# Two products of the memory gate made on GpSimd instead of VectorE, and the last gate steps one unit later

**Profiler page.** How to read it: one execution, slowest core, us unless ns; L and a number is a source line. 1 busy time by engine, 2 the same in 40 slices (tenths; PEclk the granted TensorE clock), 3 DMA queues, 4 the chain that set the end, 5 groups by cost and what they waited for, 6 DMA issues and landing times. The chain is left out here.

```text
span 4260.8 us, 74536 instructions
## 1 busy us (share of the span) xinstructions
PE 3490.0 (82%) x19938; PEld 1767.9 (41%) x19938; DVE 2860.9 (67%) x5580; ACT 1910.6 (45%) x3907; POOL 1927.8 (45%) x2024
## 2 busy tenths in 40 slices
PE   4689999999999989899999999999999996205555
PEld 2244444444444444444444444444444442003333
DVE  2567777777767676767676767676767683585542
ACT  2164646464645454545554555555555554001111
POOL 5244545444444444454545453535363621006776
PEclk8799999999999999999999999999999998557777
DMA  3416262626162626262625252525353521103332
GB/s 78 66 41 111 70 111 68 113 66 115 61 117 57 120 58 120 56 123 56 120 61 120 61 115 67 110 72 107 74 105 76 105 69 50 66 30 110 114 109 84
DMA packets 262616, 365.90 MB, mean 86 GB/s; under 512 B 93628, under 2 KB 195628, under 8 KB 249809
## 3 DMA queue, kind: packets, MB, share of 16 engines
q1 hardware_dynamic: 245840, 321.95, 35.4%
q0 software_dynamic: 16384, 39.09, 3.1%
HBM read 219.04 MB, written 151.58 MB: 87 GB/s over the span
## 5 line engine op out<-in xcount | busy, mean ns | idle before, releaser
L1078 DVE TENSOR_REDUCE mx<-MX 128x1 f32<-128x512 f32 (+3 forms) x2432 | 1511.3, 654 | 520.0 <-PE MX L652 299.3
L785 ACT ACTIVATE PR<-ES 128x512 f32<-128x512 f32 (+2 forms) x2688 | 1330.9, 537 | 1098.7 <-PE ES L616 1091.5
L616 PE MATMUL ES<-QS,KS 99*128 99x512 bf16 (+3 forms) x3072 | 967.1, 337 | 103.2 <-ACT PR L785 51.5
L648 PE MATMUL MX<-KS,QS 96*128 96x512 bf16 (+3 forms) x3072 | 913.6, 337 | 131.9 <-DVE mx L1078 131.2
L901 POOL TENSOR_SCALAR_AFFINE_SELECT PR<-PR 128x512 f32<-128x512 f32 x512 | 338.5, 661 | 1259.3 <-ACT PR L785 1257.9
L634 PE MATMUL OB<-PR,VS 128*32 128x512 f32 (+3 forms) x6144 | 691.0, 522 | 29.7 <-POOL PR L901 29.6
L648 PEld LDWEIGHTS MX<-KS,QS 96*128 96x128 bf16 x3072 | 275.1, 99 | 652.6 <-DVE mx L1078 435.6
L616 PEld LDWEIGHTS ES<-QS,KS 99*128 99x128 bf16 x3072 | 290.7, 99 | 435.3 <-ACT PR L785 177.4
L652 PE MATMUL MX<-causal,ident 128*128 128x128 bf16 (+2 forms) x1408 | 348.2, 247 | 0.0
L1408 ACT ACTIVATE gotT<-TP 128x256 f32<-128x256 f32 x128 | 49.1, 383 | 573.1 <-PE TP L1379 573.1
L634 PEld LDWEIGHTS OB<-PR,VS 128*32 128x32 f32 x6144 | 166.8, 147 | 246.2 <-issue 188.4
(11 more groups left out here) (150 smaller groups left out, 4771.3 us busy)
## 6 DMA issues: line engine op xcount, KB each, us to landing
parts_d<-parts SPq DMA_DIRECT2D x64, 768.0 KB, 4.6
QS<-parts_d SPq DMA_DIRECT2D x384, 128.0 KB, 8.1
KS<-parts_d SPq DMA_DIRECT2D x384, 128.0 KB, 8.8
vmem<-vrow SPq DMA_DIRECT2D x128, 256.0 KB, 2.1
xh<-in_x SPq DMA_DIRECT2D x16, 1024.0 KB, 6.2
VS<-vmem SPq DMA_DIRECT2D x64, 256.0 KB, 3.2
xr<-in_x SPq DMA_DIRECT2D x32, 512.0 KB, 3.8
gh<-vmem SPq DMA_DIRECT2D x32, 512.0 KB, 4.7
```

The lines of the kernel that those rows point to most:

```text
L616: mm = nc.tensor.matmul(ES[:, g % 2, w * x:w * x + w], KS[0:AROWS, q, h0 + x, P * j:P * j + P], QS[0:AROWS, q, h0 + x, t0:t0 + w], start=T ...
L648: mm = nc.tensor.matmul(MX[:, MX_BANK[c], w * x:w * x + w], QS[0:SROWS, q, h0 + x, P * i:P * i + P], KS[0:SROWS, q, h0 + x, s0:s0 + w], st ...
L785: nc.scalar.activation(PR[:, n % 3, h0:h0 + nh, 0:w], src, ACT.Exp).then_inc(s_exp, 1)
L1078: nc.vector.tensor_reduce(mx[:, h0:h0 + nh, i, s0 // HALF], MX[:, MX_BANK[c], 0:nh * w].rearrange("p (a b) -> p a b", b=w), AX, ALU.max)\
```

**Starting point.**

- time, median of 3 runs: 4274.51 us
- the profiled execution: its own time: 4262.53 us
- the profiled execution: span from first to last instruction: 4260.8 us
- TensorE matmul (PE) busy: 3490.0 us, 82%
- VectorE (DVE) busy: 2860.9 us, 67%
- ScalarE (ACT) busy: 1910.6 us, 45%
- GpSimd (POOL) busy: 1927.8 us, 45%
- mean granted clock of TensorE: 0.917

**Computes.**

```python
rd_M = jnp.einsum('bhti,bhtij->bhtj', rd, M_all)      # 6 values per head and token
score_M = jnp.sum(rd_M * rd, axis=-1)                  # first product and its sum
score_M2 = jnp.sum(rd_M * rd_M, axis=-1)               # second product and its sum
alpha = jax.nn.sigmoid(iter_mix)
mem_score = (1 - alpha) * score_M + alpha * score_M2
mem_val = x @ memv_w.T + memv_b
gate = jax.nn.sigmoid(x @ memg_w.T + memg_b)
gated = jax.nn.sigmoid(jnp.transpose(mem_score, (0, 2, 1)) * mem_scale) * gate
gated = jnp.mean(gated, axis=-1, keepdims=True)
y = x + (seq_out + gated * mem_val) @ out_w.T + out_b  # 16 batches, 1024 tokens, 16 heads
```

**Modification.** GpSimd gets a function `gate_products`, called at gate step 0 (unit 1): it writes `rd * rL` into wB and then `rd * rd` into rdM itself, and raises the new semaphore `s_gm` after each. VectorE waits for `s_gm` and takes the sums, the second one from rdM. Gate step 2, which ends in the exponential on ScalarE, stands at unit 4 instead of unit 3.

```diff
-GATE = {1: 0, 2: 1, 3: 2, 8: 3, 10: 4}
+GATE = {1: 0, 2: 1, 4: 2, 8: 3, 10: 4}
...
+            def gate_products(b):
+
+                alone.wait_ge(s_um, 16 * (b + 1))
+                alone.wait_ge(s_feat, 8 * (b + 1))
+                nc.gpsimd.tensor_tensor(wBn, rd, rL, ALU.mult).then_inc(s_gm, 1)
+                alone.wait_ge(s_gm, 2 * b + 1)
+                nc.gpsimd.tensor_tensor(rd, rd, rd, ALU.mult).then_inc(s_gm, 1)
+
             def piece(kind, b, k):
+                if kind == "gate" and k == 0:
+                    gate_products(b)
...
-                begin(f"gate{k}", b, (2, 3, 2, 2, 3)[k])
+                begin(f"gate{k}", b, (1, 2, 2, 2, 3)[k])
...
                 if k == 0:
-                    dve.wait_ge(s_um, 16 * (b + 1))
-
-                    dve.wait_ge(s_feat, 8 * (b + 1))
-                    step(nc.vector.tensor_tensor(wBn, rd, rL, ALU.mult))
+                    dve.wait_ge(s_gm, 2 * b + 1)
                     step(nc.vector.tensor_reduce(small[:, 2, :], wBn, AX, ALU.add))
                 if k == 1:
-                    step(nc.vector.tensor_tensor(wBn, rd, rd, ALU.mult))
-                    step(nc.vector.tensor_reduce(small[:, 3, :], wBn, AX, ALU.add))
+                    dve.wait_ge(s_gm, 2 * b + 2)
+                    step(nc.vector.tensor_reduce(small[:, 3, :], rd, AX, ALU.add))
```

More of the change, by code:

```diff
@@ L299, in attention @@
         wBn = wB[:, :, :].rearrange("p i f -> p (i f)").rearrange("p (n k) -> p n k", k=NP6)
+        rd = rdM[:, :, :].rearrange("p i f -> p (i f)").rearrange("p (n k) -> p n k", k=NP6)
         kind4 = [lines[:, k, :].rearrange("p (n c) -> p n c", c=4) for k in range(4)]
@@ L321, in attention @@
         s_carry = sem("s_carry")
+        s_gm = sem("s_gm")
         s_arg = sem("s_arg")
@@ L1182, in gate @@
             def gate(b, k):
-                begin(f"gate{k}", b, (2, 3, 2, 2, 3)[k])
-                rd = rdM[:, :, :].rearrange("p i f -> p (i f)").rearrange("p (n k) -> p n k", k=NP6)
+                begin(f"gate{k}", b, (1, 2, 2, 2, 3)[k])
                 over = lambda t: t.unsqueeze(1).broadcast_to([P, NT, H])
```

**After the run.** About level: a run takes 0.23% more time than it did.

The kernel after takes 4280.55 us, the median of 20 runs (4272.16 to 4291.4), and the kernel before takes 4270.68 us (20 runs). The ratio is 1.0023, with a 95% interval of 1.0015 to 1.0031: 9.9 us slower, inside what the prediction calls "within 0.3%".

What follows compares the result with a forecast made beforehand. VectorE was taken as the limit in units 1 to 5 of each batch. A net delay of about 0.5 us per batch, 16 x 0.5 = 8 us less a little hidden by jitter, gave 4280 us, range 4258 to 4304.

Steps and rivals of the forecast that it cites:

- within 0.3%: Whole kernel: the middle outcome, a time within 0.3% of the kernel before, chance 0.44.
- The place of the limit: Units 1 to 5 of each batch: VectorE is the limit, TensorE waits for free MX banks.
- The price of the passes: GpSimd's passes over 128x768: 1.82 us for two different operands, 1.47 us for a tensor with itself.
- the prediction's way to a gain: GpSimd's pass takes 1.5 us, moved steps free ScalarE: 1.0 us per batch gained, 4258 us; over 0.3% faster: 0.21.
- the first sum 1.5 us later: After the mask of unit 1: VectorE idles for GpSimd's first product and sums from 1920.1, 1.5 us later.
- 0.95 us won back at the second: Gate step 1: the second product is ready from GpSimd, so VectorE saves 0.95 us.
- The moved steps counted as zero: Last gate steps, 1.1 us of VectorE work: exponentials of unit 4 go, those of unit 5 are held up; net zero.
- the delay kept to the end: Later in the batch: TensorE mostly fills it, so about 0.5 us per batch stays, 16 x 0.5 = 8 us.

**Why the prediction was right.**

The main cause of the measured outcome, 9.9 us (0.23%) more, is the place of the first product. GpSimd came to it only after the mask of unit 1 (a unit is one of the 48 tiles of scores of a batch), so VectorE idled 2.4 us per batch (39.0 us in all) to be rid of 2.0 us of work, in units where TensorE waits for the row maxima that VectorE makes. Two runs show it. With both products issued on GpSimd ahead of the mask of unit 0 and all else as in the change, the kernel took 4254.42 us against 4272.96 us before (ratio 0.9953). With only the first product put back on VectorE, the second still on GpSimd, it took 4258.05 us (0.9967).

- The place of the limit: the prediction said that VectorE is the limit in units 1 to 5, with TensorE waiting for free MX banks, the buffers of the scores whose maxima VectorE takes. It holds. Before the change VectorE was busy 15.51 of the 16.13 us from the values of unit 0 to those of unit 4 in the batch read, and with both products early on GpSimd that stretch was 1.7 us shorter.
- The price of the passes: 1.82 and 1.47 us were read from GpSimd's other passes over 128x768, and the trace has 1.813 and 1.466 us. The kind of pass mattered: the prediction's way to a gain put the first product at 1.5 us, which is what a tensor with itself costs, not two different full tensors. Even at 1.5 us the product, started behind the mask, would have let the first sum go 1.2 us late; so the 1.0 us per batch of that way had to come from the moved steps, and no gain of theirs was measured. The Trainium skill, GPSIMD Engine Reference, section 3.1, has a `tensor_tensor` add over 2048 fp32 elements 1.96 times as long on GpSimd as on VectorE. Here, over 768 elements, the medians are 1813 against 948 ns for the first product, 1.91 times, and 1466 against 946 ns, 1.55 times, where both operands are one tensor.
- The prediction had the first sum 1.5 us later and 0.95 us won back at the second, together about 0.5 us per batch. In the batch read the first sum came 1.45 us later and the maxima that TensorE waits for 0.47 us later. From the values of unit 0 to those of unit 4 the median batch went from 16.15 to 16.60 us.
- What the prediction left out: before the change VectorE's products and GpSimd's masks held each other up. In four batches the first product took 1.09 to 1.38 us on VectorE and the stretch took 17.37 us; after the change it took 16.60 us there, 0.8 us less. So 0.5 us is the delay of most batches and not of all, and over 16 batches the stretch grew by 4.9 us in the traces (by 1.3 us with the products moved and the steps not). The traces place only part of the 9.9 us in these units.
- The moved steps counted as zero: with them alone the kernel took 4274.85 us, ratio 1.0008 (0.9997 to 1.0019). One interval between units became 0.58 us shorter and the next 0.53 us longer. ScalarE's idle time for them fell from 71.1 to 40.7 us in the kernel after, but TensorE waited longer for the exponentials of the scores: 59.7 us against 51.5 over the trace, and 58.2 with the steps moved alone. Its wait for the maxima was 135.0 us with the products moved alone, 132.0 us with both, and 131.2 us before, so part of the loss shows as waiting for the exponentials. Zero is inside the interval, and so is a loss of up to 8 us.
- The prediction had the delay kept to the end, because TensorE fills the rest of the batch. In 37 of 48 intervals between units the medians of both traces agree to 0.01 us, and no interval outside units 0 to 4 became over 0.08 us shorter, so no later slack takes it up.
- The sum: 16 x 0.5 = 8 us was forecast as the delay, 9.9 us was measured (the ratio's interval spans 6 to 13 us). The forecast time was set only 5.5 us above 4274.51 us, the median of 3 runs that was known then, so the rise came out 4.4 us too small; 20 runs of before put that median 3.8 us lower. The two errors nearly cancel, and that 4280 us falls within 1 us of the measured 4280.55 us is luck. The delay of about half a microsecond in most batches was foreseen and is not. That 16 times that delay comes near the measured 9.9 us is partly luck too, since the stretch it was read from grew by 4.9 us in all.

The alternative that the change costs because GpSimd has 3.3 us more to do per batch is ruled out by the run with both products early, where GpSimd has the same work and the kernel is faster. Another is that the late products hold up the masks behind them. The mask of unit 2 does start right behind the second product (1935.15), but it ends at 1935.78, and the values that need it begin at 1937.13. TensorE's idle time for masks fell with the change, as the rows of the values show, first before and then after:

```profile
L634 PE MATMUL OB<-PR,VS 128*32 128x512 f32 (+3 forms) x6144 | 691.0, 522 | 29.7 <-POOL PR L901 29.6
```

```profile
L636 PE MATMUL OB<-PR,VS 128*32 128x512 f32 (+3 forms) x6144 | 702.4, 530 | 25.9 <-POOL PR L903 25.9
```

**What to carry to other kernels.**

Moving work to an idle engine doesn't help if the result comes later than the old engine would have made it. Look at what stands ahead of the work in the new engine's order, here a mask that waited for the exponentials of the same unit. The same two products were made ahead of unit 0 in another run, so the place, and not the engine, decided between 0.23% slower and 0.47% faster. An engine with 45% busy time over the span can still be late at the one place where it is waited for. And compare the sum over all batches as well as the median: here the median batch lost 0.45 us in the stretch, while four of the 16 gained 0.8 us.

**What the runs showed of the hardware.**

A product of VectorE with both inputs in SBUF and a mask of GpSimd held each other up. In one batch of the kernel before, the mask and the first product started together at 1917.62, and the mask took 1.45 us instead of 0.63 us. In another the mask started first, and VectorE's product took 1.38 us instead of 0.95 us:

```profile
1054.37 0.63 POOL L901 TENSOR_SCALAR_AFFINE_SELECT PR<-PR 128x512 f32<-128x512 f32 x1 [0.30 <-ACT PR L785]
1054.43 1.38 DVE L1192 TENSOR_TENSOR wB<-rdM,lines 128x768 f32<-128x768 f32 x1
```

In the trace of before 27 of 512 masks took over 0.72 us, 22 of them beside one of the two products; after the change 5 did, and the longest took 0.81 us. The Trainium skill, SBUF — State Buffer, section "Who interferes with whom", states that such a VectorE instruction contends with a GpSimd instruction that reads SBUF; the trace agrees. Where the mask was the one held up it cost nothing in the batch read: it ended at 1919.07, and the values that need it began at 1919.79.

With both products early on GpSimd, four passes of VectorE over 128x256 (`seq<-gh,gated,seq`) took 5.10 us beside GpSimd's passes at one end of a batch, and 2.05 us before the change.
